# Low rank projection of the second layer moved behind a chunk of the down projection in slice 3

**Trace summary.** One profiled execution on the slowest core, in us unless ns is written; L12 is line 12 of the kernel. 1 busy time (PEld: TensorE's weight loads), 2 busy tenths in 40 slices (PEclk: granted clock), 3 DMA queues, 4 the chain that ended last, 5 costly groups with the idle time before them and its releaser, 6 DMA issues.

```text
span 2593.8 us, 56262 instructions
## 1 busy us (share of the span) xinstructions
PE 2548.6 (98%) x17912; PEld 2395.8 (92%) x17912; DVE 1970.7 (76%) x3235; ACT 1536.9 (59%) x2892; POOL 427.0 (16%) x580
## 2 busy tenths in 40 slices
PE   6999999999999999999999999999999999999998
PEld 5899999999999999999999999999999999999998
DVE  6888888888888888888888888877888874444555
ACT  3566666666666666666666666666666654443454
POOL 3432232222222322222222210000000000000000
PEclk9999999999999999999999999999999999999999
DMA  6866667666677667677667666556556564433454
GB/s 206 289 221 227 239 236 250 226 235 231 231 252 242 226 228 237 235 248 250 219 225 254 235 223 216 173 184 214 189 198 217 173 214 127 123 122 122 143 171 154
DMA packets 273516, 545.11 MB, mean 210 GB/s; under 512 B 69168, under 2 KB 74416, under 8 KB 273328
## 3 DMA queue, kind: packets, MB, share of 16 engines
q1 hardware_dynamic: 251520, 476.46, 54.8%
q0 software_dynamic: 21504, 67.13, 7.3%
q10 hardware_dynamic: 432, 0.80, 0.1%
HBM read 472.95 MB, written 71.30 MB: 210 GB/s over the span
## 4 chain that ended last, share of the span: by engine, by line
PE 90%; DVE 4%; issue 2%; ACT 2%; DMA 1%; SPq 0%; DVEq 0%; ACTq 0%
PE y_ps L608 9%; PE y_ps L610 9%; PE y_ps L609 9%; PE up_ps L608 7%; PE up_ps L610 7%; PE up_ps L609 7%; PE gate_ps L608 6%; PE gate_ps L609 6%; PE gate_ps L610 6%; PE pair_ps L608 6%; PE pair_ps L610 6%; PE pair_ps L609 6%; PE o_ps L608 2%; PE o_ps L610 2%; PE o_ps L609 2%
## 5 line engine op out<-in xcount | busy, mean ns | idle before, releaser
L1175 DVE TENSOR_TENSOR w_lo<-w_raw,w_hi 128x1792 fp32r<-128x1792 f32 (+1 forms) x281 | 515.0, 1833 | 148.3 <-ACT w_hi L849 145.0
L849 ACT ACTIVATE w_hi<-w_raw 128x1792 fp32r<-128x1792 f32 (+1 forms) x281 | 428.5, 1525 | 33.0 <-DMA w_bias<-we_dram 31.2
L608 PE MATMUL y_ps<-hid_hi,d_hi 128*128 128x512 f32 (+2 forms) x1120 | 422.8, 377 | 6.9 <-DVE hid_lo L1175 6.4
L610 PE MATMUL y_ps<-hid_hi,d_lo 128*128 128x512 f32 (+2 forms) x1120 | 420.8, 376 | 0.0
L609 PE MATMUL y_ps<-hid_lo,d_hi 128*128 128x512 f32 (+2 forms) x1120 | 420.3, 375 | 0.0
L608 PE MATMUL up_ps<-x_hi,w_hi 128*128 128x256 f32 (+2 forms) x1328 | 384.6, 290 | 12.4 <-DVE x_lo L1175 10.7
L610 PE MATMUL up_ps<-x_hi,w_lo 128*128 128x256 f32 (+2 forms) x1328 | 383.5, 289 | 0.0
L609 PE MATMUL up_ps<-x_lo,w_hi 128*128 128x256 f32 (+2 forms) x1328 | 383.3, 289 | 0.0
L608 PE MATMUL gate_ps<-x_hi,w_hi 128*128 128x256 f32 (+2 forms) x1120 | 324.8, 290 | 0.8 <-DVE gate L1432 0.8
L609 PE MATMUL gate_ps<-x_lo,w_hi 128*128 128x256 f32 (+2 forms) x1120 | 324.4, 290 | 0.0
L610 PE MATMUL gate_ps<-x_hi,w_lo 128*128 128x256 f32 (+2 forms) x1120 | 324.0, 289 | 0.0
(11 more groups left out here) (209 smaller groups left out, 6166.6 us busy)
## 6 DMA issues: line engine op xcount, KB each, us to landing
w_raw<-we_dram SPq DMA_DIRECT2D x433, 256.0 KB, 2.9
w_raw<-sums SPq DMA_DIRECT2D x208, 512.0 KB, 4.0
w_raw<-we_dram SPq DMA_DIRECT2D x208, 384.0 KB, 4.4
x_raw<-xt_dram SPq DMA_DIRECT2D x130, 256.5 KB
made<-we_dram POOLq DMA_DIRECT2D x64, 512.0 KB, 4.7
sums<-made POOLq DMA_DIRECT2D x256, 128.0 KB, 3.7
out<-late SPq DMA_DIRECT2D x128, 256.0 KB, 2.5
w_hi<-layer SPq DMA_DIRECT2D x105, 256.0 KB, 4.2
```

Of the source, the lines that this page charges most:

```text
L608: nc.tensor.matmul(ps, left_hi, right_hi, start=start, stop=False, skip_group_check=more)
L610: return nc.tensor.matmul(ps, left_lo, right_hi, start=False, stop=stop, skip_group_check=more)
L849: nc.scalar.activation(out, raw, ACT.Copy).then_inc(done, 1)
L1175: nc.vector.tensor_tensor(out, raw, hi, ALU.subtract).then_inc(done, 1)
```

**Old kernel.**

| | before |
|---|---|
| median of three runs | 2593.29 us (2589.53 to 2595.75) |
| the profiled execution's own time | 2595.62 us |
| its span | 2593.8 us |
| TensorE (PE) busy | 2548.6 us, 98% |
| TensorE weight loads (PEld) busy | 2395.8 us, 92% |
| VectorE (DVE) busy | 1970.7 us, 76% |
| ScalarE (ACT) busy | 1536.9 us, 59% |
| granted TensorE clock | 0.999 |
| PE share of the chain that ended last | 90% |

**Task.**

```python
expert = argmax(cond_8, axis=-1)
up   = einsum('bsd,bhd->bsh', x, W_up[expert])   + b_up[expert]
gate = einsum('bsd,bhd->bsh', x, W_gate[expert]) + b_gate[expert]
y = x + einsum('bsh,bdh->bsd', silu(up) * gate, W_down[expert]) + b_down[expert]

h = einsum('btc,erc->bter', y, As)               # the low rank part's first step
lora = einsum('bter,eor,be->bto', h, Bs, cond_8) # weighed by cond_8, then its second step
out = y + einsum('btc,oc->bto', y, W_base) + b_base + lora * 2
```

**Patch.** In slice 3 the order of two pieces on TensorE is exchanged: chunk 8 of the down projection now stands ahead of `lora_a_blocks`. VectorE's weighing of `a` goes from ahead of the slice's `up2` sum to behind it, ScalarE's rounding of `a` from ahead of the slice's second silu to behind it, and VectorE's low part of `a` from behind `up2` to behind the sum of the second half of gate. No operation is added or taken away.

```diff
@@ TensorE
                     blocks(chain, i % RING, W_S2, x_hi, x_lo, X_T2, False).then_inc(chain6_ok, 1)
+                    downs(range(lo_n, behind))
                     if i == 3:
                         lora_a_blocks(k, first)
-                    downs(range(lo_n, behind))
                     pe.wait_ge(half_ok, r + 1)
@@ ScalarE
                         split_y_block(k, X_B22)
-                    if i == 3:
-                        split_a(k, G)
                     if j == NJ - 1:
...
                         split_block(t + 1, X_T3)
+                    if i == 3:
+                        split_a(k, G)
                     act.wait_ge(up_ok, NJ * t + j + 1)
@@ VectorE
                             y_low_block(k, q)
-                        weigh_a(k, G)
...
                     nc.vector.tensor_tensor(up2[:, :], chain[:, 0:HALF], five[:, :], ALU.add).then_inc(up2_ok, 1)
+                    if i == 3:
+                        weigh_a(k, G)
...
                         weights_down(s_after, after)
-                    if i == 3:
-                        split_a(k, G)
...
                     nc.vector.tensor_tensor(gate[:, j % 2, HALF:N], half[:, :], gate_ps[:, 0:HALF],
                                             ALU.add).then_inc(gate2_ok, 1)
+                    if i == 3:
+                        split_a(k, G)
                     if i == 0:
```

**Outcome.** The edit hardly moved the run time (-0.44%).

| | before | after |
|---|---|---|
| median | 2592.85 us (6 runs) | 2581.14 us (6 runs, 2578.85 to 2584.24) |
| ratio after to before | | 0.9956, 95% interval 0.9945 to 0.9967 |
| the profiled execution's own time, its span | 2595.62, 2593.8 us | 2582.53, 2580.7 us |

The kernel became 0.44% faster, 11.7 us, with an interval of about 8.6 to 14.3 us. The forecast was 2586.5 us.

The account below looks back on a forecast made before the run. TensorE was taken to bound the kernel, its 256-column matmuls starting every 0.12 us. Stops removed, about 8 us over 26 rounds, less 1 to 2 us for new waits, gave 2586.5 us, range 2581 to 2593.5 us.

Parts of the forecast that it names:

- What bounded the place: Slice 3, before the low rank part's first step: TensorE's stream stops for the first y_lo, losing 0.45 and 0.29 us.
- chunk 8 could start at its due time: TensorE, slice 3: chunk 8 needs hid_lo, not y_lo, so it starts at 1062.92 and fills about 0.7 us.
- The size of the stop: TensorE before the low rank first step: 0.3 to 0.35 us saved in each of 26 rounds, about 8 us.
- The deduction for new waits: ScalarE's first sum of the next slice, about 0.4 us later: 1 to 2 us taken off for rounds where TensorE waits.
- The way to slower: At that sum, delay nearer 1 us: TensorE loses 0.6 us a round, 16 us, time about 2601 us; slower's chance 0.08.

**Why the prediction was right in direction and too small.**

The prediction put the gain at 6.8 us (2593.3 to 2586.5 us), and 11.7 us were measured. The 2581.14 us lie only 0.14 us inside its range of 2581 to 2593.5 us, while the runs of this kernel spread over 5.4 us, so that the time fell within was luck.

**What bounded the place: right.** The prediction said that TensorE's stream, one 256-column matmul every 0.12 us, stops in slice 3 in front of the low rank part's first step, because VectorE makes the first low part of y (y_lo) just when TensorE wants it. This is the main cause of the gain. With the exchange on TensorE alone (chunk 8 of the down projection ahead of the low rank step) the kernel took 2581.74 us against 2592.65 us, ratio 0.9956, which is the ratio of the whole change, 0.9956. And with the order of before, but x read in place of y so that nothing had to be waited for (its result is then not the layer's), it took 2579.76 us, ratio 0.9951. The wait for y_lo was therefore the cost, and chunk 8 could be put in its place because it needs only the hidden features' low part, which VectorE makes ahead of y_lo.

**That chunk 8 could start at its due time: right.** It follows the matmul ahead of it by 0.12 us, and the first y_lo is ready 0.76 us ahead of the low rank step; the prediction had put some 0.5 us.

**The size of the stop: this is the step that failed.** The prediction counted 0.3 to 0.35 us in each of 26 rounds, about 8 us, from the delay of the first low rank matmul alone, read in four rounds. Summed over 25 rounds, from the first low rank step to the 26th, TensorE lost 6.05 us there, 0.24 us a round (13 of the 25 rounds lost under 0.1 us, and the other 12 from 0.15 to 0.61), and 7.01 us more behind it, 0.28 us a round. Two things were left out. The matmul behind a stop comes late once more: in one round the second low rank matmul started 0.20 us behind the first, and not 0.12. And there was a second stop, in front of the seventh matmul, which reads the next y block: 0.06 us late, with another 0.11 us behind it. With x read in place of y both stops were gone, and 0.22 us were left behind the first matmul in 25 rounds. So the delay at the entry was rather smaller than counted, and the whole was 0.52 us a round. The change took 12.4 us of these 13.1 us away.

**The deduction for new waits: not found where it was put.** The prediction took off 1 to 2 us because the low part of `a`, now ahead of the hidden products on VectorE, sets back ScalarE's first sum of the next slice. The sum did go back by 0.36 us, where 0.4 had been put, and ended 0.35 to 0.38 us ahead of TensorE's need in every round, against 0.72 us in nearly all rounds before, so TensorE lost nothing there. The way to slower, a delay near 1 us that would cost TensorE 0.6 us a round and make the time 2601 us, didn't come about; it was also priced too high, as with 0.72 us of room a delay of 1 us leaves 0.28 us a round, some 7 us and not 16. With these moves alone the kernel took 2592.14 us, ratio 1.0001 (0.9992 to 1.0010): VectorE's and ScalarE's part of the change gave nothing and cost nothing that can be measured, though in that trace two rounds did stop at this sum, for 0.28 and 0.22 us.

**What stays open.** The 25 rounds together became 9.1 us shorter (1958.0 to 1948.9 us), and not 12.4: away from the low rank step they lose 23.0 us after the change and 19.6 us before; with the exchange alone they lose 21.2 us, and with x in place of y 19.9 us. Of the 3.4 us, 1.8 us arise in front of the last block product of the first None slice (a slice of the second layer), where TensorE waits for the low part of another sum of y: 0.64 us before, 2.42 us after. But that place lost 1.11 us with the exchange alone, 1.09 us with the moves alone and 1.69 us with x in place of y, so neither part of the change alone can be named as its cause. The stretch behind the 25 rounds was 4.6 us shorter in the trace of after, yet it varies from 506.2 to 510.8 us among the five traces in no order that follows the changes; it isn't counted as an effect.

The largest stop that is left in the rounds is of the same kind: in slice 1 chunk 0 of the down projection waits for the low part of slice 0's hidden features. In one round after the change VectorE ends that low part at 1043.41 and the chunk starts at 1043.54, where it was due at 1043.43. Over the 25 rounds it comes some 4.5 us late, and the matmul behind it another 2.5 us. No run here tried other work ahead of it.

**What to carry to other kernels.**

Where one saturated engine stops in front of work whose operand comes late, look for work beside it whose operands the slower engine makes earlier in its own order, and put that first: here three matmuls, 0.7 us together, took away 12.4 us of stops in 25 rounds, with no operation less. To price a stop, subtract the usual spacing from the starts until the stream runs at its pace again, and look at every wait within the group; the gap in front of its first operation held less than half of the loss. Moves on engines that aren't the bound should be tried apart from the rest: here they were the larger part of the diff and none of the gain.

**What the runs showed of the hardware.**

The list of waits hides short stops of TensorE. For 200 to 2060 us of before it has, of the low rank step,

```profile
PE o_ps L608 <- DVE y_lo L1175: 2.7, 8, 0.5
```

that is 2.7 us in 8 waits (the last column is the longest), and in after no such line, while the starts of the matmuls tell of 13.1 us in 25 rounds, nearly all of which lie in this stretch. A matmul is recorded with 0.28 us where the next starts 0.12 us behind it, so a stop of up to about 0.16 us shows no idle time at all, and a longer one shows that much less.

A stop also costs more than its wait. The weight loads' timeline shows it, in before

```profile
1062.69 0.19 PEld L610 LDWEIGHTS pair_ps<-x_hi,w_lo 128*128 128x128 f32 x1
1063.18 0.19 PEld L608 LDWEIGHTS o_ps<-y_hi,r_hi 128*128 128x128 f32 x1 [0.31 <-issue]
1063.29 0.19 PEld L609 LDWEIGHTS o_ps<-y_lo,r_hi 128*128 128x128 f32 x1
```

and in after

```profile
1059.50 0.19 PEld L608 LDWEIGHTS o_ps<-y_hi,r_hi 128*128 128x128 f32 x1
1059.74 0.19 PEld L609 LDWEIGHTS o_ps<-y_lo,r_hi 128*128 128x128 f32 x1
```

In after the load of the first low rank matmul's weights began 0.23 us ahead of that matmul (1059.50 to 1059.73), together with chunk 8's last matmul. In before that load began 0.11 us behind the end of y_lo and only 0.03 us ahead of its matmul (1063.18 to 1063.21). The load behind it led by 0.12 us again (1063.29 to 1063.41), about as much as a load ahead of the stop did (1062.69 to 1062.80), and that matmul came 0.08 us late. The Trainium skill says in "TensorE: Matmul & The Clock Gate", section "Architectural detail: the array is 16× 32×32, not 1× 128×128", that TensorE's queue can pull weight loads ahead of matmuls in flight. The trace agrees: 0.23 us of lead behind a 512-column matmul and 0.11 us behind a 256-column one in the unbroken stream, 0.03 us after the stop. That the lost lead is what makes the second matmul late is a reading of these rows; no run here took it apart.
